# A ViT block on one core: padded layout written by the layer norm, earlier clearings, the last q and k pair behind the first scores, and ten unread products

### What is the reference?

```python
h = tok(x, weight, class_token, pos_embedding)            # (16, 37, 256), ternary weights, int8 rows
h = h + attn(layernorm(h), Wqkv, Wout, bout)
h = h + ffn(layernorm(h), w_q, w_k, w_gate, value_experts, output_experts)

def attn(x, Wqkv, Wout, bout):                            # 16 heads of 16
    q, k, v = split(x @ Wqkv)
    num = exp(rot(q) @ rot(k).T * scale)                  # rotated q and k
    den = sum(exp(q @ k.T * scale))                       # unrotated, over all keys
    return (where(causal, num / den, 0) @ v) @ Wout + bout
```

### Which lines change?

1. `x1hi` and `x1lo` are written with the padded step of 64 columns at once; `x1hi2`, `x1lo2` and `x1_apart` are gone. A q or k job now streams SE = 38 columns an image (304 instead of 296), and the rotation's buffers have that step too.
2. GpSimd clears `vblk` and `kun` at its start, `krot` and `ones` behind the first `rrms`, and the gaps of `x1hi` and `x1lo` behind the second. The buffers are placed so that they are free by then.
3. The two `krot` copies of each rotation move from ACT (`keys_turned`) to the end of DVE's `rope`.
4. Jobs 10 and 11 and their reads stand behind the first scores; `rope(3)` stands behind `causal(0)`. Their banks are 6 and 7 instead of 4 and 5, those of jobs 8 and 9 are 4 and 5 instead of 0 and 1.
5. `keep_clock(n, bank)` issues n products of 512 columns that nobody reads: four ahead of the first scores, two, one and one around the turns of the second layer norm, two ahead of `out_proj(4)`.

```diff
+SE = S + S % 2
+QH = B // 2 * SE
@@ buffers
-        x1hi = sbuf(proj, "x1hi", [P, KC, TP], F32R, "right")
-        x1hi2 = sbuf(proj, "x1hi2", [P, KC, B, DH2], F32R, "right")
+        x1hi = sbuf(proj, "x1hi", [P, KC, B, DH2], F32R, "right")
...
-        PJB = [0, 1] + [2, 3] + [4, 5] + [6, 7] + [0, 1] + [4, 5]
+        PJB = [0, 1] + [2, 3] + [4, 5] + [6, 7] + [4, 5] + [6, 7]
-        RSTEPS = 6
+        RSTEPS = 8
@@ GpSimd
-            pool.memset(ones[:], 1.0).then_inc(sm["pool_setup"], 1)
             pool.memset(half_neg[:], -0.5).then_inc(sm["pool_setup"], 1)
-            for apart in (x1hi2, x1lo2):
-                pool.memset(apart[:, :, :, S:].bitcast(F32), 0.0).then_inc(sm["apart_zero"], 1)
+            pool.memset(vblk[:].rearrange("p i h a b -> p (i h a b)"), 0.0).then_inc(sm["vblk_zero"], 1)
+            pool.memset(kun[:, :, :, S:DH2], 0.0).then_inc(sm["keys_zero"], 1)
...
+                if g == 0:
+                    pool.memset(krot[:, :, :, S:DH2], 0.0).then_inc(sm["keys_zero"], 1)
+                    pool.memset(ones[:], 1.0).then_inc(sm["pool_setup"], 1)
+                elif g == 1:
+                    for apart in (x1hi, x1lo):
+                        pool.memset(apart[:, :, :, S:].bitcast(F32), 0.0).then_inc(sm["apart_zero"], 1)
@@ ScalarE
-            for n in range(NPJ):
+            for n in range(NPJ - 2):
                 proj_read(n)
-                if n == 2:
-                    x1_apart(0)
-                elif n == 4:
-                    x1_apart(1)
-                elif n in (5, 7, 9):
-                    keys_turned((n - 5) // 2)
...
                 if b == 0:
-                    keys_turned(3)
+                    proj_read(NPJ - 2)
+                    proj_read(NPJ - 1)
@@ VectorE, rope and its order
+                for j in range(2):
+                    many(dve.tensor_scalar(krot[:, c, im, DH2 * j:DH2 * j + S], tmp[:, 1], cols("par")[:, j:j + 1],
+                                           None, ALU.mult))
...
-            for r in range(2 * KC):
-                rope(r)
+            rope(0)
+            dve.wait_ge(sm["keys_zero"], 2)
+            rope(1)
+            rope(2)
             causal(0)
+            rope(3)
@@ TensorE
+            def keep_clock(n, bank):
+
+                pe.wait_ge(sm["w2hi_ready"], 1)
+                for _ in range(n):
+                    pe.matmul(ps[:, bank, :], w2hi[:, 0, 0:P], w2hi[:, 0, 0:512], start=True, stop=True)
...
                 if b == kind == 0:
+                    bank_free(NEARLY - 1)
+                    keep_clock(4, 0)
...
                 scores(b, 0)
-                if b:
+                if b == 0:
+                    proj_job(NPJ - 2)
+                    proj_job(NPJ - 1)
+                else:
                     denominators(b - 1)
...
             pe.wait_ge(sm["w2lo_ready"], 4)
+            keep_clock(2, 0)
```

More of the change, by code:

```diff
@@ L145, in vit_block @@
         wqlo = sbuf(proj, "wqlo", [P, NW, KC, D], F32R, "right")
-        x1hi = sbuf(proj, "x1hi", [P, KC, TP], F32R, "right")
-        x1lo = sbuf(proj, "x1lo", [P, KC, TP], F32R, "right")
-        x1hi2 = sbuf(proj, "x1hi2", [P, KC, B, DH2], F32R, "right")
-        x1lo2 = sbuf(proj, "x1lo2", [P, KC, B, DH2], F32R, "right")
+        x1hi = sbuf(proj, "x1hi", [P, KC, B, DH2], F32R, "right")
+        x1lo = sbuf(proj, "x1lo", [P, KC, B, DH2], F32R, "right")
         wo = sbuf(first, "wo", [P, KC, D])
         biasb = sbuf(first, "biasb", [R, 2, D])
+        kun = sbuf(first, "kun", [P, KC, B, QR])
+        krot = sbuf(first, "krot", [P, KC, B, QR])
+        w2raw = sbuf(first, "w2raw", [P, KC, W2C])
+        vblk = sbuf(first, "vblk", [QR, B, PAIRS, 2, DH1])
         tok = ExitStack()
@@ L172, in vit_block @@
         tok.close()
-        ropet = sbuf(first, "ropet", [P, 2, 2, HALF])
-        ropex = sbuf(first, "ropex", [P, 2, HALF])
-        partner = sbuf(first, "partner", [P, 2, HALF])
+        ropet = sbuf(first, "ropet", [P, 2, 2, QH])
+        ropex = sbuf(first, "ropex", [P, 2, QH])
+        partner = sbuf(first, "partner", [P, 2, QH])
         qun = sbuf(first, "qun", [P, KC, B, JS, S])
-        kun = sbuf(first, "kun", [P, KC, B, QR])
         qrot = sbuf(first, "qrot", [P, KC, B, JS, S])
-        krot = sbuf(first, "krot", [P, KC, B, QR])
-        vblk = sbuf(first, "vblk", [QR, B, PAIRS, 2, DH1])
-        w2raw = sbuf(first, "w2raw", [P, KC, W2C])
+        rden = sbuf(proj, "rden", [P, UN * S], F32, "right")
+        yT = sbuf(proj, "yT", [P, KC, TP], F32, "right")
+        en = sbuf(proj, "en", [QR, 2, 2, RT, KC, 2, JS, S], F32, "right")
+        ed = sbuf(proj, "ed", [QR, RT, KC, BI, JS, S], F32, "right")
         proj.close()
[L183 to L188, removed]
         first.close()
@@ L464, in _ @@
                     rstd_of(0, g + 2)
[L466 to L469, removed]
             pool.wait_ge(sm["x1lo_ready"], G)
@@ L632, in _ @@
                 w2_hi(g - 2)
[L634 to L637, removed]
-                    act.activation(apart[:, :, im, 0:S], src, ACT.Copy).then_inc(sm["x1_apart"], 1)
             def exps(b, kind):
@@ L926, in rope @@
                 for j in range(2):
[L927 to L928 removed]
+                    many(dve.tensor_scalar(qrot[:, c, im, j], tmp[:, 0], cols("par")[:, 4 + j:5 + j], None, ALU.mult))
+                for j in range(2):
+                    many(dve.tensor_scalar(krot[:, c, im, DH2 * j:DH2 * j + S], tmp[:, 1], cols("par")[:, j:j + 1],
+                                           None, ALU.mult))
             def causal(b):
@@ L1228, in _ @@
                     proj_job(n)
-            for n in range(NSTART, NPJ):
+            for n in range(NSTART, NPJ - 2):
                 proj_job(n)
+            def keep_clock(n, bank):
+                pe.wait_ge(sm["w2hi_ready"], 1)
+                for _ in range(n):
+                    pe.matmul(ps[:, bank, :], w2hi[:, 0, 0:P], w2hi[:, 0, 0:512], start=True, stop=True)
             def scores(b, kind):
@@ L1236, in scores @@
                 pe.wait_ge(sm["rope_t"], RSTEPS * KC * late)
-                pe.wait_ge(sm["krot_ready"], KC * late)
                 pe.wait_ge(sm["act_read"], act_reads(PJ.index(("qk", late - 1, KC - 1, 1))))
                 if b == kind == 0:
-                    for n in range(NPJ):
-                        if PJB[n] < 4 and n not in PJPREV:
-                            bank_free(n)
+                    bank_free(NEARLY - 1)
+                    keep_clock(4, 0)
                 for t in range(2):
```

55 lines of the change are left out of this document (23 added, 32 removed).

### What did one profiled run look like?

The page is one execution under the profiler, slowest core; times in us unless marked ns, Lnnn a source line. Parts: engine busy times, 40 slices in busy tenths (PEclk is TensorE's granted clock), DMA queues, the critical chain, the costliest instruction groups (busy, mean ns, idle before and its releaser), DMA issues.

```text
span 260.8 us, 5163 instructions
## 1 busy us (share of the span) xinstructions
PE 222.7 (85%) x2079; PEld 192.4 (74%) x2079; DVE 181.9 (70%) x316; ACT 99.8 (38%) x196; POOL 79.1 (30%) x82
## 2 busy tenths in 40 slices
PE   0146845977899996999999999999999999999994
PEld 0026735966788865899766777777898999999993
DVE  2678995935556268679343766866579997979982
ACT  3677636698544213254444126235520211120000
POOL 4153887200023205240031653775666000000000
PEclk9999995696555579799999999999999999999999
DMA  6995000000000000200034100604700542461102
GB/s 183 252 324 218 1 3 0 1 0 3 3 3 0 3 3 0 80 4 0 0 96 161 64 21 1 230 14 148 200 3 26 188 152 86 154 188 48 48 0 94
DMA packets 7181, 19.56 MB, mean 75 GB/s; under 512 B 1043, under 2 KB 1878, under 8 KB 7030
## 3 DMA queue, kind: packets, MB, share of 16 engines
q1 hardware_dynamic: 7158, 19.24, 23.0%
HBM read 18.55 MB, written 0.68 MB: 74 GB/s over the span
## 4 chain that ended last, share of the span: by engine, by line
PE 48%; DVE 27%; ACT 9%; issue 8%; POOL 4%; DMA 3%; SPq 0%; DVEq 0%; ACTq 0%; POOLq 0%
PE ps L267 10%; PE ps L269 9%; PE ps L268 9%; DVE gx L1119 7%; PE ps L1254 7%; DMA tw<-tok_weight 3%; DVE xhat L836 3%; PE ps L1297 3%; ACT vblk L596 2%; PE ps L1454 2%; DVE oelo L1093 2%; PE ps L1272 1%; DVE amax L796 1%; DVE stat L825 1%; PE ps L1284 1%
## 5 line engine op out<-in xcount | busy, mean ns | idle before, releaser
L1119 DVE TENSOR_TENSOR gx<-maskb,oT 128x1184 fp32r<-128x1184 bf16 x31 | 42.3, 1411 | 0.6 <-PE ps L269 0.5
L267 PE MATMUL ps<-gx,oelo 128*128 128x296 f32 x124 | 37.8, 304 | 0.6 <-DVE gx L1119 0.6
L1056 DVE COPY_PREDICATED v<-onehot,ps 128x512 f32<-128x512 uint8 (+3 forms) x40 | 25.7, 660 | 17.6 <-PE ps L269 17.3
L269 PE MATMUL ps<-gx,oehi 128*128 128x296 f32 x124 | 37.2, 300 | 0.0
L268 PE MATMUL ps<-gx,oehi 128*128 128x296 f32 x124 | 37.0, 298 | 0.0
L267 PE MATMUL ps<-vehi,x2lo 128*128 128x512 f32 (+3 forms) x90 | 35.2, 392 | 0.0
L268 PE MATMUL ps<-velo,x2hi 128*128 128x512 f32 (+3 forms) x90 | 33.3, 370 | 0.0
L269 PE MATMUL ps<-vehi,x2hi 128*128 128x512 f32 (+3 forms) x90 | 33.2, 369 | 0.0
L486 POOL TENSOR_TENSOR velo<-veraw,vehi 128x1024 fp32r<-128x1024 f32 x8 | 19.1, 2389 | 23.4 <-ACT vehi L680 17.3
L267 PEld LDWEIGHTS ps<-gx,oelo 128*128 128x128 f32 x124 | 23.3, 188 | 1.8 <-issue 1.4
L268 PEld LDWEIGHTS ps<-gx,oehi 128*128 128x128 f32 x124 | 23.4, 188 | 0.0
(11 more groups left out here) (167 smaller groups left out, 508.4 us busy)
## 6 DMA issues: line engine op xcount, KB each, us to landing
maskb<-mask_rows SPq DMA_DIRECT2D x32, 148.0 KB, 3.7
veraw<-value_w SPq DMA_DIRECT2D x8, 512.0 KB, 3.8
oeraw<-output_w SPq DMA_DIRECT2D x8, 512.0 KB, 3.6
xp<-x_rows SPq DMA_DIRECT2D x6, 336.0 KB, 9.9
w2raw<-w_qkgate SPq DMA_DIRECT2D x1, 1088.0 KB, 14.6
tw<-tok_weight SPq DMA_DIRECT2D x1, 768.0 KB, 8.5
wqraw<-w_qkv SPq DMA_DIRECT2D x1, 768.0 KB, 12.5
out<-yo SPq DMA_DIRECT2D x4, 148.0 KB, 1.9
```

What stands on the lines that cost most here:

```text
L267: pe.matmul(o, llo, rhi, start=start, stop=False)
L269: return pe.matmul(o, lhi, rhi, start=False, stop=stop)
L1056: dve.copy_predicated(v2[0:m, t, h0:h1], bcast(onehot[0:m, t, h0:h1, e], 2, DH2), ps[0:m, JBANK[n], 0:(h1 - h0) * DH2].rearrange("p (a b) ...
L1119: dve.tensor_tensor(gx[:, k % NGR].rearrange("p a b t -> p a (b t)"), bcast(maskb[:, w % NMR, k % MEU], 1, 2), oT[:, c % 2].bitcast(F32), ...
```

### What were the times without the change?

| what | us |
|---|---|
| median of 3 runs (lowest, highest) | 263.17 (259.93, 264.06) |
| the profiled execution | 263.35 |
| its span, first to last instruction | 260.8 |
| outside the span | 2.55 |

### What happened to the run time?

Change in run time: -7.8%.

| | before | after |
|---|---|---|
| median (lowest to highest) | 262.55 us, 4 runs (259.93 to 264.06) | 241.33 us, 4 runs (240.89 to 242.05) |
| profiled execution, its span | 263.35, 260.8 | 240.89, 238.1 |

The ratio is 0.9225, 95% interval 0.9148 to 0.9303: 8% faster. The prediction said 244.0 with 240.3 to 255.5 as its range. Measured against the profiled execution, as the sum was made, the change took 263.35 - 240.89 = 22.5 us off, where 19.5 were forecast; between the medians it is 21.2.

A forecast was written before the change was run, and what follows sets the result against it. TensorE was taken as held up by others from 36.6 to 60.3 us, then itself the bound at half clock to 92.1. 18.0 + 1.0 + 0.8 - 0.1 - 0.2 = 19.5 off 263.35 gave 243.9, said as 244; range 240.3 to 255.5.

The forecast's parts named there:

- my own forecast case: Whole kernel: clock falls ahead of the first scores, returns by 56.5 us and attention holds it; 242 to 247 us, chance 0.46.
- the premise that attention holds: Attention, entered at 2.4 GHz, keeps that clock, as the second norm's small products did at 0.98 in 101.00:104.60.
- The 4.7 us of the stall: Last xhat on DVE: 5.12 us falls to 0.41 once GpSimd's three clearings no longer stand beside it, 4.7 us less.
- The 18.0 for out_proj(0): End of attention: out_proj(0) starts at 74.1 instead of 92.09 us, 18.0 us earlier.
- I take it that it falls: 48.8 + 1.7 = 50.5: Gap ahead of first scores: clock falls, so the four unread products take 1.7 us from 48.8, ending at 50.5.
- I take 0.95 for attend: Attention at 2.4 GHz: attend takes 0.95 us instead of 1.14, its 64 short products having less to win.
- the half that I took: Second norm, out_proj(4,5): a held clock would save 1.6 us, 3.57 to 1.98; half of it, 0.8, was counted.
- The gap doesn't let the clock fall: Rival, gap ahead of the first scores: clock stays up, 3.4 us less, 240.6 us; chance 0.15.
- Attention doesn't hold: Rival, attention: clock falls in batch 0 and stays low, 254.5 us; chance 0.22.
- The change does less: Rival, last xhat: the stall isn't the clearings' and stays at 5 us, 4.7 of the gain gone, 248.6 us; chance 0.03.
- Slower by the gapped operand: Rival, q/k products: runs of 38 columns at step 64 stream slower, 22 us more, 266 or 276 us; chance 0.02.
- my own sign, 0.14: q/k products: the forecast is wrong altogether if they grow beyond 0.14 us each at full clock.

The follow-up runs named there:

- Part 4 undone: Changed kernel without the four unread products ahead of the first scores, with jobs 10 and 11, their reads, banks and rope(3) in their old places: 252.26 us.
- the first version with eight products: Changed kernel with eight unread products in the wait for the rotations ahead of the first scores, replacing the four behind it; second norm's six kept: 238.38 us.

### Why was the prediction right?

**The mechanism was the forecast's.** A microsecond won ahead of 110 us is won in the end, the stall was the clearings', the rotations set the first scores, the clock falls at the wait and jobs 10 and 11 bring it back, attention holds it. By the profile after, each of these happened, the fall 1.8 us behind the wait's end and not in it. "Part 4 undone" showed what a wait does that has no jobs 10 and 11 behind it, and the kernel before with sixteen products that attention holds what it is given. The number is less good than the mechanism: the median, 241.33, is below the 242 to 247 of my own forecast case and 1.0 us from the lower end of the range. And the premise that attention holds had a weak row under it: in 101.00:104.60 half of TensorE's twelve records were products of 296 columns, not small ones.

**The stall and the start of the scores.** x1_lo(5) ended at 37.43 (forecast 37.6), rope(0) started at 39.34 (39.4), job 9's last product at 45.79 (45.7), the unread products at 48.54 (48.8). The 39.34 and the 45.79 were right by luck: in this execution the clock was low for part of jobs 0 and 1, which cost 0.9 us that I had not foreseen, and without it rope(0) starts at 38.43 and job 9 ends 0.8 us earlier, as in the first version with eight products. I had job 9 held by the banks of jobs 4 and 5; TensorE never waited there. The 4.7 us of the stall were those of the profiled execution; in another it was 3.57 us in place of 5.12. The early clearings cost nothing that a row shows, where I had put 0.1.

**Sum, term by term.** The 18.0 for out_proj(0) was 20.3 (92.09 to 71.75). The step that was mis-sized is "I take it that it falls: 48.8 + 1.7 = 50.5". It fell 1.5 us later: the four products took 1.10 instead of 1.7, scores(0,0) 2.31 instead of 2.93, jobs 10 and 11 2.7 instead of 3.0. With the 0.26 of the earlier start, scores(0,1) began at 54.67 instead of 56.45. "I take 0.95 for attend" was the other: it took 0.73 (56.25 to 56.98), 0.64 of its 1.14; the short products gain less than the scores (1.58 of 2.93, 0.54), but more than I allowed them. So scores(1,0) started at 56.98 instead of 59.1, and the 2.1 to 2.4 us were kept to the end, since rope(3), causal(1) and the last reciprocal came as much earlier. The first out_proj pair gave its 1.0. Out_proj(4) gave 1.6 and not the half that I took: its own two unread products are right beside it, and without the six it is at 3.73. 20.3 + 1.0 + 1.6 = 22.9, against 22.5 measured; 0.2 of the difference is time outside the span (2.79 us against 2.55).

**Rivals.** *The gap doesn't let the clock fall* (240.6) was nearer to the time than my 244, but not what happened in this profile: it did fall, and the term for attention made up for it. It is a matter of the single execution: after the same wait it was down at once in one (scores(0,0) 3.00), later in another (2.38), not at all in a third (1.65). Between the versions without the four, out_proj(0) started at 69.19 where it didn't fall and at 70.87 where it did. *Attention doesn't hold* was priced at 254.5 and didn't come; the nearest to it, a wait that took the clock ahead of attend(0), made 252.26. *The change does less*: I priced a stall that remains at 4.7; with the clearings back it costs 1.3 to 2.7, as the late start closes the wait in which the clock falls. *Slower by the gapped operand*: at 2.4 GHz the 304-column products start 0.147 to 0.149 us apart (with part 4 undone), the 296-column ones without gaps 0.135 to 0.138 (kernel before, with early clearings and twelve products). By my own sign, 0.14, I was "wrong altogether"; but the sign was drawn too tight, since 0.136 x 304/296 is 0.140 already. The rest, 0.007 or more a product, is not explained; all of it is 48 x 0.012 = 0.6 us, far from the 1.5 ns a column of the rival.

**What each part is worth.** The clock through attention is most of it: sixteen products alone gave 10.4 us net of the 5.3 that they take. The clearings alone gave 4.0. Parts 1, 3 and 4 together gave 2 to 4.6 by an estimate; part 4's order alone gave 3.1 between two profiles in which the clock never falls, and it puts jobs 10 and 11 where they bring the clock back. The four products ahead of the first scores stand 1.10 us on the path and gave nothing: without them 238.82, and the changed kernel 241.33 and 239.95 on other chips. How much parts 1 and 3 give each was not tried apart.

The Trainium skill (TensorE: Matmul & The Clock Gate, "What's actually happening") says that the throttled state is the default and that activity releases it. The first half fits the falls behind waits here, though not every wait brought one (2.45 us without, in one execution). By the second, attention at full occupancy should have come back by itself; 24.46 of 24.50 us busy at 0.50 speak against it, in this form, for small products. By that rule the unread products ahead of attention would have been for nothing.

### What carries over to other kernels?

Read the granted clock at the place where a long stretch of small products begins, for what it has there it keeps: filling one wait of 5 us ahead of it with products that nobody reads was worth 11 us here. Such products belong in the wait, ahead of the semaphore that ends it, where they are free as long as they fit in; behind it they stand on the path. And compare versions in which the clock does the same: part 4's order seemed worth 1.0 us beside the changed kernel and was worth 3.1 beside a version that held the clock too. And price a stall with what it does to the waits behind it: one that delays everything can also close a gap.

### What did the runs show of the hardware?

- Attention's products (64 x 74 and 101 x 37, with 101 x 296 for the denominators) held 2.4 GHz over 17 us while TensorE was busy 16.22 of them, and never won it in 24.5 us at 24.46 busy. The same instructions do both; only the clock at their start differs (in the kernel before with early clearings, by the twelve products ahead).
- A wait of 2.45 to 2.47 us ahead of the scores ended in three ways in three executions: no fall, a fall at its end, a fall 1.8 us behind it, in scores(0,0) (there with the four unread products between).
- In three profiles, two of them of the changed kernel, the clock also fell near 33 us, behind waits of 0.83 us; in three others with the same waits (the two without the four, the first with eight in the wait) it did not. Two windows of the first one:

```profile
32.00:34.00 2.00, 1.51 (x8) 1.35 (x8) 1.90 (x8) 0.90 (x2) 0.84 (x2) 0.82 0.00 0
34.00:36.00 2.00, 1.92 (x9) 1.62 (x8) 1.43 (x4) 0.90 (x2) 0.67 (x1) 0.50 0.04 8
```

- GpSimd's clearings held a DVE scale of 111 x 256 for 5.12 us in two executions, through all three of them, and for 3.57 us in a third, through the first alone, but neither a one-element scale (0.21) nor a maximum over 111 x 768 (0.95). A cast of 128 x 128 beside the clearing of kun took 0.32 instead of 0.22.
